# A rebuilt prologue in an early-fusion transformer layer: split load counters, half of the images patched later, and V of the first image from its patches

## The chip, the cores and the metric

The kernel runs on one core of a Trainium2 chip. The core has TensorE (PE, with a queue PEld for its weight loads), VectorE (DVE), ScalarE (ACT), GpSimd (POOL) and SyncE (SP), which issues most of the transfers. The engines follow their own instruction streams and wait for each other only at semaphores. The metric is the device time of one execution in microseconds, as the median of several runs.

## The reference

```python
h = tok(x, W, b, pos)                      # 8 images 224x224, 7x7 patches: (8, 1024, 49) @ W.T + b + pos
h = concatenate([h, txt], axis=1)          # 77 text tokens: 1101 tokens per batch, D = 256
# attention: one head of width 256, float32
n = layernorm(h); q, k, v = n @ Wq.T + bq, n @ Wk.T + bk, n @ Wv.T + bv
row_mask = (q[:, :, 0] != 0) & (k[:, :, 0] != 0)
prob = softmax(where(mask, q @ k.T / 16, -1e9)); prob = where(mask, prob, 0)
h = h + (prob @ v) @ Wo.T + bo
# a mixture of 8 experts (256 -> 512 -> 256), 2 of them chosen per batch, gelu, layer norm; added to h
h = h + ffn(layernorm(h), Wr, br, W1, b1, W2, b2, gamma, beta)
```

## The kernel before, in words

All eight batches are held in SBUF (Z, nine tiles of 128 tokens per batch, three chunks of three tiles). Work in full precision is done on TensorE in three products of a high part and a low part in the type fp32r (names ending in `_hi` and `_lo`); the split takes one instruction on ScalarE (high) and one on VectorE or GpSimd (low). Order and waits are written by hand: each engine has its own program, and semaphores count.

The weights are folded once: `A` = Wq.T Wk stands for q and k together (`queries` makes G = A x, `scores_of` multiplies G with x), and `fold` holds Wv.T Wo.T and three columns for the masks. `cm` is the mean row by which `fold` is centred.

The **prologue** runs from the start to the first `turn_probs` (L1428). It is serial in this order. SyncE issues 17 transfers; thirteen of them count on one semaphore (`ld_w`), and GpSimd (L498), VectorE (L825) and TensorE (L1216) wait for all thirteen, the position table among them, before anything is done with a weight. Meanwhile both halves of the images are split in two and turned, 64 transposes of 128x98, and VectorE and ScalarE each copy half of the turned groups away (`patch_views`). Then the weights are folded, one step after another; then the patches of batch 0 are embedded (L1268, L1269), the mean row is made (L1383), and for each chunk the tokens are normalised, turned, split, and multiplied by the folded V weights with 6 products per tile (`values`, L1278). `pos_values` (L1372) makes the product of the position table and `fold` (tile VP), with which the V of batches 1 to 7 comes from the patches in 2 products per tile. At last come the queries of chunk 0, the scores of its first tile (L1414), their maximum (`shift`, L939 to L943) and the exponentials (L655).

The **loop** has one body per chunk, 24 in all. In it TensorE turns the probabilities (`turn_probs`), makes the next scores, attends, and in between embeds, turns and projects the same chunk of the next batch; the order of these is the same in each body. GpSimd does the small steps of the layer norms (`ln1_and_bo`, `ln2_sum`). The expert stage follows.

```python
pe.wait_ge(ld_w, 16 * 13)                       # L1216; the same wait on GpSimd (L498) and VectorE (L825)
exp_tile(0, 0, 0)                               # L676, ScalarE: the last step that the loop waits for
```

## Time and profile before

| what | value |
|---|---|
| median of 3 runs | 1130.47 us (1128.1 to 1131.28) |
| the profiled execution | 1130.84 us, of which its span is 1129.3 us |
| TensorE busy over the span | 1096.2 us (97%) |
| first `turn_probs` starts at | 71.06 us |
| TensorE busy from 0 to 71.06 us | 50.40 us |
| TensorE busy from 97.11 to 680 us (loop) | 582.45 of 582.89 us |
| VectorE, ScalarE, GpSimd busy over the span | 915.3, 552.7, 465.8 us |

Times within the profile are counted from the start of its span. The span leaves out 1.54 us of the profiled execution. "Busy" counts an engine's instructions from start to end; TensorE's instructions overlap by their pipeline, so that a sum over instructions is above the time they take in a row.

### The profile page before, as it was taken

How to read it: one execution, taken by the hardware profiler on the slowest of the kernel's cores; microseconds unless marked ns; L12 is line 12 of the kernel's file. 1: busy time of each engine (PE TensorE's matmuls, PEld its weight loads, DVE VectorE, ACT ScalarE, POOL GpSimd, SP SyncE). 2: the span in 40 equal slices, each digit the busy share in tenths (PEclk: the TensorE clock that was granted, in tenths of full speed). 3: DMA queues.
4: the chain of work that ended last, by engine and by line, in shares of the span. 5: the costliest groups of instructions: out<-in, count | busy, mean ns of one | idle time of the engine just before them, and what ended most of it. 6: DMA issues, size and time to landing. Idle time of an engine off the chain costs nothing.

```text
span 1129.3 us, 21751 instructions
## 1 busy us (share of the span) xinstructions
PE 1096.2 (97%) x7938; PEld 1077.8 (95%) x7938; DVE 915.3 (81%) x2327; ACT 552.7 (49%) x1160; POOL 465.8 (41%) x786
## 2 busy tenths in 40 slices
PE   6789999999999999999999998999999999999998
PEld 6689999999999999999999998899999999999997
DVE  5758888888888888888888655788888898888885
ACT  3234434344434434443344334676676766766752
POOL 4414334433433334433343233654445454453541
PEclk9899999999999999999999998999999999999999
DMA  5000000000000000000000001403031221303000
GB/s 167 1 1 1 1 1 1 1 2 1 1 2 1 1 1 1 2 1 1 2 1 2 1 1 40 139 30 110 17 109 35 92 94 37 106 29 97 29 27 27
DMA packets 39420, 34.28 MB, mean 30 GB/s; under 512 B 12483, under 2 KB 35219, under 8 KB 39315
## 3 DMA queue, kind: packets, MB, share of 16 engines
q1 hardware_dynamic: 39315, 32.91, 9.3%
q8 instruction: 63, 1.03, 0.4%
q14 instruction: 42, 0.34, 0.1%
HBM read 23.88 MB, written 9.02 MB: 29 GB/s over the span
## 4 chain that ended last, share of the span: by engine, by line
PE 91%; DVE 4%; DMA 2%; POOL 1%; SPq 1%; issue 1%; ACT 0%; DVEq 0%; POOLq 0%; ACTq 0%
PE ps L1262 40%; PE ps L1338 21%; PE ps L1551 17%; PE ps L1201 9%; PE ps L1284 1%; DMA posb<-in_L_tok_pos 1%; PE ps L1268 1%; DVE h_lo L1080 1%; PE ps L1269 1%; DMA w_raw<-in_L_ffn_W 1%; PE ps L1285 1%; POOL w_hi L589 1%; DVE w_lo L1057 0%; PE ps L1372 0%; POOL x2s L576 0%
## 5 line engine op out<-in xcount | busy, mean ns | idle before, releaser
L1338 PE MATMUL ps<-V_hi,PT_hi 128*128 128x256 f32 (+3 forms) x648 | 183.1, 283 | 1.1 <-DVE PT_lo L1011 1.1
L1338 PE MATMUL ps<-V_hi,PT_lo 128*128 128x256 f32 (+3 forms) x648 | 182.9, 282 | 0.0
L1338 PE MATMUL ps<-V_lo,PT_hi 128*128 128x256 f32 (+3 forms) x648 | 182.7, 282 | 0.0
L655 ACT ACTIVATE probs<-ps,smax 128x1101 f32<-128x1101 f32 (+1 forms) x72 | 85.0, 1181 | 169.9 <-DVE smax L943 169.9
L1551 PE MATMUL ps<-w_hi,h_hi 128*128 128x256 f32 (+1 forms) x576 | 166.2, 289 | 1.9 <-DVE h_lo L1080 1.6
L1551 PE MATMUL ps<-w_hi,h_lo 128*128 128x256 f32 (+1 forms) x576 | 161.7, 281 | 0.0
L1551 PE MATMUL ps<-w_lo,h_hi 128*128 128x256 f32 (+1 forms) x576 | 161.2, 280 | 0.0
L769 ACT ACTIVATE gel<-ps,b_sb 128x384 f32<-128x384 f32 (+1 forms) x192 | 106.6, 555 | 103.7 <-PE ps L1262 83.1
L1262 PE MATMUL ps<-xT_hi,G_hi 128*128 128x368 f32 (+1 forms) x432 | 149.0, 345 | 1.3 <-DVE G_lo L928 1.3
L1080 DVE TENSOR_TENSOR h_lo<-gel,h_hi 128x384 fp32r<-128x384 f32 (+1 forms) x192 | 122.9, 683 | 27.4 <-ACT h_hi L772 27.4
L1262 PE MATMUL ps<-xT_lo,G_hi 128*128 128x368 f32 (+1 forms) x432 | 142.9, 331 | 0.0
L1262 PE MATMUL ps<-xT_hi,G_lo 128*128 128x368 f32 (+1 forms) x432 | 142.8, 331 | 0.0
L1262 PE MATMUL ps<-xf_hi,w_hi 128*128 128x384 f32 (+1 forms) x384 | 127.6, 332 | 1.3 <-DVE w_lo L1052 1.3
L1262 PE MATMUL ps<-xf_lo,w_hi 128*128 128x384 f32 (+1 forms) x384 | 127.4, 332 | 0.0
L1262 PE MATMUL ps<-xf_hi,w_lo 128*128 128x384 f32 (+1 forms) x384 | 127.3, 331 | 0.0
L523 POOL TENSOR_SCALAR ve<-mv 128x1 f32<-128x1 f32 (+1 forms) x72 | 16.0, 222 | 257.0 <-DVE mv L973 257.0
L1338 PEld LDWEIGHTS ps<-V_hi,PT_hi 128*128 128x128 f32 (+3 forms) x648 | 120.1, 185 | 1.3 <-DVE PT_lo L1011 1.3
L1338 PEld LDWEIGHTS ps<-V_lo,PT_hi 128*128 128x128 f32 (+3 forms) x648 | 120.5, 186 | 0.0
L1338 PEld LDWEIGHTS ps<-V_hi,PT_lo 128*128 128x128 f32 (+3 forms) x648 | 120.4, 186 | 0.0
L1011 DVE TENSOR_TENSOR PT_lo<-ps,PT_hi 128x384 fp32r<-128x384 f32 x216 | 106.1, 547 | 13.2 <-ACT PT_hi L686 13.0
L939 DVE TENSOR_REDUCE smax<-ps 128x1 f32<-128x1101 f32 (+1 forms) x72 | 93.5, 1299 | 20.9 <-PE ps L1262 20.9
L1551 PEld LDWEIGHTS ps<-w_hi,h_hi 128*128 128x128 f32 (+1 forms) x576 | 105.6, 183 | 2.9 <-DVE h_lo L1080 2.2
(212 smaller groups left out, 2829.6 us busy)
## 6 DMA issues: line engine op xcount, KB each, us to landing
w_raw<-in_L_ffn_W SPq DMA_DIRECT2D x31, 512.0 KB, 5.4
out<-yb SPq DMA_DIRECT2D x64, 128.0 KB, 1.7
b_raw<-in_L_ffn_b SPq DMA_DIRECT2D x16, 128.0 KB, 5.8
img<-in_x SPq DMA_DIRECT2D x2, 784.0 KB, 5.2
posb<-in_L_tok_pos SPq DMA_DIRECT2D x1, 1024.0 KB, 9.6
Z<-in_txt SPq DMA_DIRECT2D x1, 616.0 KB
out<-yb SPq DMA_DIRECT2D x8, 77.0 KB
w_raw<-in_L_ffn_W SPq DMA_DIRECT2D x2, 256.0 KB, 2.9
```

Source lines behind the costliest of these rows:

```text
L523: pool.tensor_scalar(ve2[0:r, j:j + 1], mv2[0:r, j, 1:2], EPS, None, ALU.add).then_inc(ve2_done, 1)
L589: pool.tensor_scalar(w2_at(w2_hi, 0, k), w2_at(w2_raw, 0, k), route_w[:, k:k + 1], None, ALU.mult).then_inc(w2_hid, 1)
L655: act.activation(probs[0:r, 0:S].rearrange("p (a b) -> p a b", b=SW), scores[0:r], ACT.Exp, bias=smax[0:r, j, 2:3], scale=SCALE, accum_out ...
L769: act.activation(gel[:, f % 4, 0:w], ps[:, f % 4, 0:w], ACT.Gelu, bias=b1_sb[:, b * NF + f:b * NF + f + 1]).then_inc(gelu_done, 1)
L939: dve.reduce_max(smax[0:r, j, 0:1], scores[0:r], AX_XY).then_inc(max_done, 1)
L1011: dve.tensor_tensor(PT_lo[:, s, :].rearrange("p a b -> p (a b)"), ps[:, TB[u], 0:CW], PT_hi[:, s, :].rearrange("p a b -> p (a b)").bitcast ...
L1080: dve.tensor_tensor(h_lo[:, slot(c, f), 0:w], gel[:, f % 4, 0:w], h_hi[:, slot(c, f), 0:w].bitcast(F32), ALU.subtract).then_inc(h_lod, 1)
L1201: return pe.transpose(dst[:, 0:rows], src[0:rows], ident[0:rows, 0:rows])
L1262: m = pe.matmul(dst, lhs[a][h], rhs[r][h], start=(n == 0), stop=(n == 3 * DH - 1))
L1268: pe.matmul(ps[:, bank, 0:D], p, wt_hi[:], start=True, stop=False)
L1338: m = pe.matmul(ps[0:r, OB, 0:D], PT[0:kr, kt, 0:r], v_at(V, b, kt, kr), start=(n == 0), stop=(n == 3 * NT - 1))
L1551: ins = pe.matmul(y_psum(j, r), H[:, slot(c, f), j * P:j * P + r], w2_at(W, b, k)[:, q * D:(q + 1) * D], start=(i == 0), stop=(i == 3 * NF ...
```

## The change

Six things change. Apart from the last, they lie before the loop or in its first nine bodies.

1. Each load counts on its own semaphore. Wo and Wv are issued first, then the first image block; Wq, Wk and the three bias columns are issued by ScalarE, ahead of its other work. The position table comes in two halves, and GpSimd adds the token bias to each half by itself.
2. Only the block of the first four images is split and turned in the prologue (32 transposes in four quarters, copied away by VectorE and ScalarE in turn). The block of the last four is split by GpSimd into free rows of Z, and turned four columns at a time at the end of the bodies 0 to 7 of the loop; ScalarE copies each group away, and the next body's `embed` waits for it.
3. Folding stands between these: Wo is turned and Wv folded before the images, the three columns behind them, A behind the embedding.
4. V of the eight patch tiles of batch 0 comes from the patches with 2 products per tile and VP, as in the later batches; VP is copied tile by tile. Only the ninth tile, with the text, keeps its 6 products, and these stand in body 0.
5. In the prologue ScalarE takes several copies from VectorE and normalises chunks 1 and 2; GpSimd makes the low part of V of the eight patch tiles, and adds `bo` to the nine tiles behind that.
6. `vf` has three buffers instead of two; `value_sum` waits for the low part of V three tiles back (`v_lo`); the mask columns are made in `token_info`, apart from the low part.

The place of the first steps on TensorE, before (images first, then all the weights):

```order
L1201 MATMUL ps<-ident,imp 98x128 x64
L1219 MATMUL ps<-ident,wo_sb 128x128 x4
L1223 MATMUL ps<-ident,wt_sb 98x128 x2
L1227 MATMUL ps<-wk_sb,wq_sb 128x256 x4
L1233 MATMUL ps<-woT,wv_sb 128x256 x4
L1239 MATMUL ps<-ident,wq_sb 128x1
```

and now:

```order
L1358 MATMUL ps<-ident,wo_sb 128x128 x4
L1365 MATMUL ps<-woT,wv_sb 128x256 x4
L1370 MATMUL ps<-ident,wt_sb 98x128 x2
L1352 MATMUL ps<-ident,imp 98x128 x32
L1385 MATMUL ps<-ident,wq_sb 128x1
```

The turning of Wo, the product of Wv and Wo and the turning of the patch weights went ahead of the images, 32 of the 64 image transposes left this place, and the product of Wq and Wk moved behind the embedding.

The first steps of ScalarE, before (`imp` and `Z_r` are the image split and the patches):

```order
L615 ACT_TABLE_LOAD
L615 ACTIVATE imp<-img 128x32x49
L619 ACTIVATE Z_r<-ps 98x32x4 x32
L660 ACTIVATE Z<-ps 128x260
L639 ACTIVATE Z<-ps 128x512 x2
L625 ACTIVATE xT_hi<-ps 128x2x128 x3
```

and now:

```order
L701 DMA wq_sb<-in_L_attn_Wq 128x2x256
L701 DMA wk_sb<-in_L_attn_Wk 128x2x256
L704 DMA bcol<-in_L_attn_bq 128x2x1
L704 DMA bcol<-in_L_attn_bk 128x2x1
L704 DMA bcol<-in_L_attn_bv 128x2x1
L761 ACT_TABLE_LOAD
L761 ACTIVATE woT<-ps 128x512
L764 ACTIVATE imp<-img 128x16x49
L767 ACTIVATE fold<-ps 128x2x256
L732 ACTIVATE Z_r<-ps 98x32x8
```

Five transfers stand ahead of all else, the copy of the turned Wo comes before the image, and the patches are copied in four larger pieces instead of 32.

GpSimd around its first layer norm in the prologue, before (`ve` and `rs` are the norm's two steps, `Z<-Z,bo_row` adds `bo` to a tile, `fold` is centred):

```order
L545 TENSOR_SCALAR br_row<-br_row 8x8
L510 TENSOR_SCALAR ve<-mv 128x3
L512 TENSOR_TENSOR rs<-ve,half_neg 128x3
L516 TENSOR_TENSOR Z<-Z,bo_row 128x256 x3
L549 TENSOR_TENSOR fold<-fold,Z 128x520
```

and now, from the end of the third chunk's layer norm (`nm`) to the first layer norm of the loop (`ve`):

```order
L620 TENSOR_SCALAR nm<-mv,rs 128x1 x3
L623 TENSOR_TENSOR WV_lo<-fold,WV_hi 128x520
L627 TENSOR_SCALAR Z_r<-img 128x8x49 x4
L631 TENSOR_TENSOR Z_r<-img,Z_r 128x8x49 x4
L634 TENSOR_TENSOR V_lo<-vf,V_hi 128x256 x8
L582 TENSOR_TENSOR Z<-Z,bo_row 128x256 x8
L582 TENSOR_TENSOR Z<-Z,bo_row 77x256
L573 TENSOR_SCALAR ve<-mv 128x3
```

The additions of `bo` left the chunks' layer norms and stand in one row, behind the low part of the V weights, eight steps on the second image block and eight low parts of V; the loop's first layer norm stands behind all of them.

The diff, cut to its core:

```diff
+        def second_image(g):
+
+            rows = Z_r[:, (4 + g) * NT:(4 + g) * NT + 4, :].rearrange("p t d -> p (t d)").rearrange(
+                "p (j x) -> p j x", x=P)
+            return (rows[:, :, 0:PD].rearrange("p j (r k) -> p j r k", r=PATCH),
+                    rows[:, :, PD:KD].rearrange("p j (r k) -> p j r k", r=PATCH),
+                    img[:, 1, :].rearrange("p (r j k) -> p j r k", r=PATCH, j=SIDE)[:, g * JQ:(g + 1) * JQ])
...
+        def second_column(j):
+
+            rows = Z[:, (4 + j // JQ) * NT:(4 + j // JQ) * NT + 4, :].rearrange("p t d -> p (t d)")
+            return rows[:, (j % JQ) * P:(j % JQ) * P + KD]
...
+        VB0 = (AUX, OB, T0, AUX, OB, T0, AUX, OB, AUX)
...
-            for g in range(2):
+            for w_dram, w_sb, done in ((Wo, wo_sb, ld_wo), (Wv, wv_sb, ld_wv)):
+                sp.dma_start(w_sb[:], w_dram.rearrange("(h p) d -> p h d", p=P)).then_inc(done, 16)
...
+            load_image(0)
...
+                sp.dma_start(wt_sb[:, :, twice, :], Wt.rearrange("(h p) k -> p h k", p=P)).then_inc(ld_wt, 16)
+            sp.dma_start(bt_row[:], bt.partition_broadcast(P)).then_inc(ld_bt, 16)
+            load_pos(0)
+            load_pos(1)
...
+            load_image(1)
...
-            pool.wait_ge(ld_w, 16 * 13)
...
+            pool.wait_ge(ld_bt, 16)
+            for k in range(2):
+                half = posb[:, k * NIT // 2:(k + 1) * NIT // 2, :]
+                pool.wait_ge(ld_pos[k], 16)
+                pool.tensor_tensor(half, half, bt_row[:].unsqueeze(1).to_broadcast([P, NIT // 2, D]), ALU.add
+                                   ).then_inc(posb_done, 1)
+            pool.wait_ge(ld_bias, 48)
...
+            pool.wait_ge(wv_hi, 1)
+            pool.tensor_tensor(WV_lo[:], fold[:], WV_hi[:].bitcast(F32), ALU.subtract).then_inc(wv_lo, 1)
+            pool.wait_ge(ld_img[1], 16)
+            for g in range(4):
+                hi, lo, raw_img = second_image(g)
+                pool.tensor_scalar(hi, raw_img, 1.0, None, ALU.mult).then_inc(im1_hi, 1)
+            for g in range(4):
+                hi, lo, raw_img = second_image(g)
+                pool.wait_ge(im1_hi, g + 1)
+                pool.tensor_tensor(lo, raw_img, hi.bitcast(F32), ALU.subtract).then_inc(im1_lo, 1)
+            for T in range(NIT):
+                pool.wait_ge(v_hi, T + 1)
+                pool.tensor_tensor(v_at(V_lo, 0, T, P), vf[:, T % TC, 0:D], v_at(V_hi, 0, T, P).bitcast(F32), ALU.subtract
+                                   ).then_inc(v_lo, 1)
+            for c in range(NC):
+                add_bo(0, c)
...
+            for w_dram, w_sb in ((Wq, wq_sb), (Wk, wk_sb)):
+                act.dma_start(w_sb[:], w_dram.rearrange("(h p) d -> p h d", p=P)).then_inc(ld_qk, 16)
+            with nc.allow_non_contiguous_dma("three bias vectors laid on partitions, once"):
+                for n, b_dram in enumerate((bq, bk, bv)):
+                    act.dma_start(bcol[:, n, :], b_dram.rearrange("(h p) -> p h", p=P)).then_inc(ld_bias, 16)
...
+            def normal1(c):
+                act.wait_ge(nm1_done, c * TC)
+                for j in range(TC):
...
+                    act.activation(xn[0:r, j, :], z_at(i, r), ACT.Identity, bias=nm1[0:r, i:i + 1], scale=rs1[0:r, i:i + 1]
+                                   ).then_inc(xn_ready, 1)
...
+            def take_group(g):
+                act.wait_ge(im1_ready, g + 1)
+                dst, src = group_view(g)
+                act.activation(dst, src, ACT.Copy).then_inc(im1_done, 1)
...
+            act.wait_ge(wot_turned, 1)
+            act.activation(woT[:].rearrange("p h d -> p (h d)"), ps[:, 6, :], ACT.Copy).then_inc(wot_done, 1)
+            act.wait_ge(ld_img[0], 16)
+            hi, lo, raw_img = first_image(1)
+            act.activation(hi, raw_img, ACT.Copy).then_inc(lay_hi[1], 1)
...
+            split_chunk(0)
+            normal1(1)
...
+            act.wait_ge(centred, 1)
+            act.activation(WV_hi[:], fold[:], ACT.Copy).then_inc(wv_hi, 1)
+            copy_VP(0, 0)
+            copy_VP(1, 1)
...
+            normal1(2)
+            copy_VP(2, 0)
+            copy_VP(3, 1)
+            split_chunk(2)
+            copy_VP(4, 0)
+            copy_VP(5, 1)
+            for T in range(4):
+                split_v(0, T // TC, T % TC)
+            copy_VP(6, T1)
             exp_tile(0, 0, 0)
-            copy_VP(2, (AUX, OB))
-            copy_VP(3, (T1, T2))
+            copy_VP(7, T2)
+            for T in range(4, NT):
+                split_v(0, T // TC, T % TC)
+            act.wait_ge(im1_lo, 4)
...
+                        if b * NC + c < NG1:
+                            take_group(b * NC + c)
...
+            def take_quarter(q):
+                dve.wait_ge(q_ready, q + 1)
+                for dst, src in quarter_views(q):
+                    dve.tensor_copy(dst, src).then_inc(ev_dve, 1)
+
+            take_quarter(0)
+            dve.wait_ge(wtt_ready, 1)
+            dve.tensor_copy(wt_hi[:], ps[0:KD, 6, 0:D]).then_inc(wt_first, 1)
+            dve.wait_ge(wt_first, 1)
+            dve.tensor_tensor(wt_lo[:], ps[0:KD, 6, 0:D], wt_hi[:].bitcast(F32), ALU.subtract).then_inc(wt_done, 1)
+            take_quarter(2)
...
+            def add_pair(k):
+                dve.wait_ge(h_ready, 2 * k + 2)
+                dve.wait_ge(posb_done, 1 + k // 2)
+                dve.tensor_tensor(Z[:, 2 * k:2 * k + 2, :].rearrange("p t d -> p (t d)"), ps[:, 2 + k, :],
+                                  posb[:, 2 * k:2 * k + 2, :].rearrange("p t d -> p (t d)"), ALU.add).then_inc(h_done, 2)
...
             def value_sum(b, c, j, bank):
...
+                if t >= TC:
+                    dve.wait_ge(v_info, 3 * (t - 2))
+                    dve.wait_ge(v_lo, min(t - 2, NT))
                 dve.wait_ge(v_ready, t + 1)
...
+                    dve.wait_ge(vp_done, NIT if b else c * TC + j + 1)
+                    dve.wait_ge(rs1_done, b * NC + c + 1)
...
+            sum_of(0)
+            sum_of(1)
+            low_chunk(2)
+            info_of(0)
+            info_of(1)
+            sum_of(2)
+            info_of(2)
+            sum_of(3)
+            info_of(3)
             shift(0, 0, 0)
+            for T in range(4, 7):
+                sum_of(T)
+                info_of(T)
+            sum_of(7)
+            sum_of(8)
+            low_v(0, 2, 2)
...
+                        if b == 0 and c == 0:
+                            info_of(7)
+                            info_of(8)
...
-                            low_v(b + 1, c, 1)
-                            low_v(b + 1, c, 2)
+                            for n in (1, 2):
+                                token_info(b + 1, c, n)
+                                low_v(b + 1, c, n)
...
+            pe.wait_ge(ld_wo, 16)
...
+            pe.wait_ge(ld_wv, 16)
+            pe.wait_ge(wot_done, 1)
...
+            pe.wait_ge(ld_wt, 32)
...
+            for q in range(4):
+                pe.wait_ge(lay_lo, 1 + q // 2)
+                if q == 3:
+                    pe.wait_ge(ev_dve, 2)
+                for k in range(JQ):
+                    m = turn(ps[0:KD, QB[q] + k // 4, (k % 4) * P:(k % 4 + 1) * P],
+                             imp[:, q * JQ + k].rearrange("p a k -> p (a k)").bitcast(F32), P)
+                m.then_inc(q_ready, 1)
+            pe.wait_ge(wt_done, 1)
+            pe.wait_ge(ld_qk, 32)
+            pe.wait_ge(ld_bias, 48)
...
+                    if b:
+                        pe.wait_ge(staged, (b - 1) * NC + c + 1)
+                    p = pst[:, j * P:(j + 1) * P] if b else patches(0, (c * TC + j) * P, P)
...
+            pe.wait_ge(wt_done, 1)
+            pe.wait_ge(ev_dve, 4)
+            pe.wait_ge(ev_act, 3)
+            for T in range(4):
+                embed(0, T, 2 + T // 2, (T % 2) * D)
+            pe.wait_ge(fold_done, 1)
+            pe.wait_ge(cols_done, 1)
...
+            pe.wait_ge(ev_act, 4)
+            turn_pos(0, 0)
+            turn_pos(1, 1)
+            pe.wait_ge(cm_copied, 1)
+            for hd in range(DH):
...
+            pe.wait_ge(h_done, NIT)
...
+            pos_values(0, 0)
+            pe.wait_ge(vp_copied, 4)
+            pos_values(1, 1)
+            pe.wait_ge(xt_lo, TC)
+            turn_chunk(1)
+            pe.wait_ge(a_lo, 1)
+            pe.wait_ge(vb_done, 2)
             queries(0, 0)
+            pe.wait_ge(vp_done, 1)
+            pos_values(2, 0)
+            pe.wait_ge(vp_done, 2)
+            pos_values(3, 1)
+            pe.wait_ge(g_lo, DH)
+            values_of(0)
+            values_of(1)
+            pe.wait_ge(xt_lo, 2 * TC)
+            turn_chunk(2)
+            pe.wait_ge(vp_done, 3)
+            pos_values(4, 0)
+            pe.wait_ge(vp_done, 4)
+            pos_values(5, 1)
+            pe.wait_ge(xt_lo, 2 * TC + 1)
+            values_of(2)
+            for T in (3, 4):
+                pe.wait_ge(v_f, T - 2)
+                values_of(T)
+            pe.wait_ge(vp_done, 6)
             scores_of(0, 0, 0)
-            pos_values(2, (AUX, OB))
-            pe.wait_ge(ws_done, 1)
-            pos_values(3, (T1, T2))
-            pe.wait_ge(vp_done, NIT // 2)
+            pe.wait_ge(v_f, 3)
+            values_of(5)
+            pos_values(6, T1)
+            pe.wait_ge(v_f, 4)
+            values_of(6)
+            pos_values(7, T2)
+            pe.wait_ge(v_f, 5)
+            values_of(7)
...
-                turn_probs(b, c, 0, [[(v_f, pn - 1)], [(v_f, pn)], []])
+                if m == 0:
+                    turn_probs(b, c, 0, [[(v_f, 6)], [(vp_done, NIT)], []])
+                    pe.wait_ge(v_f, 7)
+                    values_of(8)
+                else:
+                    turn_probs(b, c, 0, [[(v_f, pn - 1)], [(v_f, pn)], []])
                 scores_of(b, c, 1)
+                if m == 0:
+                    pe.wait_ge(v_f, NT)
                 if has_next:
+                    if 0 < m <= NG1:
+                        pe.wait_ge(im1_done, m)
...
+                    if m < NG1:
+                        pe.wait_ge(v_f, pn + 1)
+                        pe.wait_ge(im1_lo, 4)
+                        for k in range(4):
+                            i = turn(ps[0:KD, AUX, k * P:(k + 1) * P], second_column(4 * m + k), P)
+                        i.then_inc(im1_ready, 1)
```

## Rows read from the trace of the kernel before

**Rows 1.** The first line of the page.

```profile
span 1129.3 us, 21751 instructions
```

**Rows 2.** Windows: length, busy us (instructions) of PE, PEld, DVE, ACT, POOL, PEclk, DMA share, GB/s.

```profile
0.00:71.06 71.06, 50.40 (x293) 45.00 (x293) 42.13 (x144) 22.11 (x65) 23.55 (x37) 0.93 0.22 67
8.29:19.10 10.81, 9.80 (x64) 9.29 (x64) 7.03 (x32) 6.83 (x33) 3.40 (x1) 1.00 0.81 208
28.50:34.00 5.50, 5.46 (x21) 4.96 (x22) 4.02 (x14) 0.00 (x0) 1.15 (x2) 0.50 0.00 1
71.06:97.11 26.05, 26.05 (x193) 26.02 (x193) 20.40 (x56) 10.41 (x23) 7.56 (x14) 1.00 0.01 2
97.11:680.00 582.89, 582.45 (x4299) 573.02 (x4298) 484.98 (x1439) 237.38 (x524) 224.83 (x428) 1.00 0.00 1
```

**Rows 3.** Timeline of PE in the first body: start us, length us, line, count [idle before].

```profile
71.06 1.20 PE L1201 MATMUL ps<-ident,probs 128*128 128x128 f32 x9 [0.78 <-ACT VP L643]
72.01 0.42 PE L1262 MATMUL ps<-xT_hi,G_hi 128*128 128x368 f32 x1
...
83.11 0.82 PE L1201 MATMUL ps<-ident,xn 128*128 128x128 f32 x6
```

**Rows 4.** The chain that ended last: start us, length us, what.

```profile
9.51 9.59 DMA posb<-in_L_tok_pos
```

**Rows 5.** Timeline of DVE: the split of the first image and the first patches.

```profile
5.33 0.98 DVE L808 CAST imp<-img 128x1568 fp32r<-128x1568 f32 x1 [5.33 <-DMA img<-in_x]
6.35 1.79 DVE L810 TENSOR_TENSOR imp<-img,imp 128x1568 fp32r<-128x1568 f32 x1
9.38 0.88 DVE L814 CAST Z_r<-ps 98x128 fp32r<-98x128 f32 x4 [1.25 <-PE ps L1201]
11.09 0.88 DVE L814 CAST Z_r<-ps 98x128 fp32r<-98x128 f32 x4 [0.82 <-PE ps L1201]
```

**Rows 6.** Windows without engines: length, PEclk, DMA share, GB/s.

```profile
4.00:6.00 2.00, 1.00 1.02 408
```

**Rows 7.** Timeline of SP, the issue of two of the bias columns.

```profile
5.47 0.48 SPq L398 DMA_DIRECT2D bcol<-in_L_attn_bq  x1
6.00 1.07 SPq L398 DMA_DIRECT2D bcol<-in_L_attn_bk  x1
```

**Rows 8.** Timeline of ACT: its table load and the first exponentials.

```profile
0.80 1.28 ACT L615 ACT_TABLE_LOAD   x1 [0.80 <-PEq L1586]
...
68.75 1.18 ACT L655 ACTIVATE probs<-ps,smax 128x1101 f32<-128x1101 f32 x1 [5.97 <-DVE smax L943]
```

**Rows 9.** Timeline of PE in the prologue.

```profile
19.86 1.89 PE L1227 MATMUL ps<-wk_sb,wq_sb 128*128 128x256 f32 x8
...
23.31 0.28 PE L1239 MATMUL ps<-ident,wq_sb 128*128 128x1 f32 x2
...
25.91 1.11 PE L1250 MATMUL ps<-woT,bbc 128*128 128x256 f32 x4
...
63.48 0.44 PE L1262 MATMUL ps<-xT_hi,G_hi 128*128 128x368 f32 x1 [1.32 <-DVE G_lo L928]
...
66.62 3.67 PE L1372 MATMUL ps<-fold,Z 128*128 128x260 f32 x16
```

**Rows 10.** Timeline of DVE, two sums for V in the first body.

```profile
95.60 0.42 DVE L900 TENSOR_TENSOR vf<-ps,VP 128x260 f32<-128x260 f32 x1
...
97.33 0.15 DVE L915 TENSOR_SCALAR q_zero<-vf 128x1 f32<-128x1 f32 x1
```

**Rows 11.** Groups of POOL by shape: count | busy us, mean ns | idle before.

```profile
L516 POOL TENSOR_TENSOR Z<-Z,bo_row 128x256 f32<-128x256 f32 x64 | 49.0, 791 | 27.9 <-DVE xn L882 27.9
...
L589 POOL TENSOR_SCALAR w_hi<-w_raw,route_w 128x1024 fp32r<-128x1024 f32 x2 | 6.1, 3080 | 12.0 <-DMA w_raw<-in_L_ffn_W 12.0
...
L495 POOL TENSOR_TENSOR imp<-img,imp 128x1568 fp32r<-128x1568 f32 x1 | 3.4, 3402 | 7.4 <-ACT imp L615 7.4
...
L501 POOL TENSOR_SCALAR bbc<-ones,bcol 128x128 f32<-128x128 f32 x4 | 2.4, 615 | 6.8 <-DMA posb<-in_L_tok_pos 6.8
```

More of the change, by code:

```diff
@@ new lines, in _ @@
+            act.wait_ge(ld_img[0], 16)
+            hi, lo, raw_img = first_image(1)
+            act.activation(hi, raw_img, ACT.Copy).then_inc(lay_hi[1], 1)
+            act.wait_ge(wv_folded, 1)
+            act.wait_ge(c_fold, 1)
+            act.activation(fold[:, :, 0:D], ps[:, 7, :].rearrange("p (h d) -> p h d", h=DH), ACT.Copy).then_inc(fold_done, 1)
+            for q in (1, 3):
+                for part in range(2):
+                    take_quarter(q, part)
+            act.wait_ge(cols_ready, 1)
@@ new lines, in _ @@
+            for hd in range(DH):
+                for he in range(DH):
+                    m = pe.matmul(ps[:, 7, hd * D:(hd + 1) * D], wq_sb[:, he, hd * P:(hd + 1) * P], wk_sb[:, he, :],
+                                  start=(he == 0), stop=(he == DH - 1))
+            m.then_inc(a_ready, 1)
+            pe.wait_ge(posb_done, 2)
+            pe.wait_ge(vp_copied, 1)
+            turn_pos(2, 0)
+            pe.wait_ge(vp_copied, 2)
+            turn_pos(3, 1)
+            pe.wait_ge(c_bbc, 4)
@@ new lines, in _ @@
+            pe.wait_ge(gb_done, 1)
+            for he in range(DH):
+                pe.matmul(ps[:, 6, 0:D], bbc[:, 1, he, :], woT[:, he, :], start=(he == 0), stop=(he == DH - 1))
+            for he in range(DH):
+                m = pe.matmul(ps[:, 6, D:D + 1], bbc[:, 0, he, :], bcol[:, 1, he:he + 1],
+                              start=(he == 0), stop=(he == DH - 1))
+            m.then_inc(brow_ready, 1)
+            pe.wait_ge(h_done, NIT)
+            turn_chunk(0)
+            pe.wait_ge(centred, 1)
```

457 lines of the change are left out of this document (208 added, 249 removed).

## The prediction

> **What bounds the kernel now.** I read the page's first line for the span, 1129.3 us [rows 1], then busy time by stage: from 97.11 to 680 us TensorE is busy for 582.45 of 582.89 us, and in the first body for all of its 26.05 us [rows 2]. In the loop nothing can be gained but by taking instructions from TensorE, and whatever starts the loop earlier ends the kernel as much earlier. Before the first `turn_probs` at 71.06 us [rows 3] TensorE is busy for 50.40 of 71.06 us [rows 2]: 20.7 us of waiting are there to be had, and some of the work. The chain of waits names the largest: the position table, issued at 9.51 us, lands 9.59 us later, at 19.1 us [rows 4], and all work on weights waits for it, since thirteen loads share a semaphore.
>
> The TensorE rows then give its speed. In the first transposes VectorE's groups follow each other from 9.38 to 11.09 us [rows 5], with eight transposes of 128 columns between: 0.213 us each. In the loop nine take from 71.06 to 72.01 us [rows 3], 0.106 us each. So TensorE begins at half speed, 1.2 GHz. From 28.5 to 34 us the clock column itself reads 0.50, behind a stretch of one-column products, and 21 instructions of embedding and mean row take 5.46 us [rows 2].
>
> **The change, step by step.** I follow the new chain to the first `turn_probs`, with durations of before.
>
> *The first image.* It landed at 5.33 us [rows 5]; the DMA engines were full meanwhile (share 1.02, 408 GB/s [rows 6]). Wo and Wv, 512 KB, now stand ahead of it on its queue, Wq and Wk, as much, on ScalarE's. 512 KB more at 408 GB/s are 1.3 us, 1024 KB are 2.6 us: 6.6 to 7.9 us. The engines are full either way, so I take 7.6.
>
> *Its split.* Half of the 0.98 and half of the 1.79 us [rows 5]: the first half is ready at 9.0 us.
>
> *ScalarE's five issues.* No row shows one. On SyncE the bias columns took 0.48 and 1.07 us [rows 7]; five make 2.4 to 5.4 us, from 0.8 us on. I take the mean, 3.9, and 1.28 for the table load that now follows [rows 8]: ScalarE is free at 6.0 us, at the ends 4.5 or 7.5.
>
> *Wv product.* Wo has landed by then and is turned; ScalarE copies it by 6.6 us. Eight instructions of 256 columns take 1.75 us warm [rows 9] and 3.5 at half speed: 10.1, with the patch weights' two turns 10.5 us. So the issues and TensorE are late here, not the image. The first quarter runs at half speed (8 x 0.213 = 1.7), three more at 0.95 (8 x 0.106 and the gaps): 15.0 us. By four copies of 128 elements in 0.88 us [rows 5] a quarter is copied away in at most 1.8, and two engines take turns, so that the fourth quarter isn't held up.
>
> *Columns*, 23.31 to 25.91 us before [rows 9]: 2.6 us, to 17.6. *Embedding and mean row*: 5.4 us as before, at half speed, since the one-column products stand ahead of them again: 23.0; warm they would take 2.7.
>
> *Positions, A, bias row, chunk 0*: 22 turns (2.3), 1.75 for A, 1.3 for the row: 28.4 us. *Patch weights, two position tiles, chunk 1, queries*: a position tile has four instructions, 3.67 / 16 x 4 = 0.92 us [rows 9]. 0.92 + 1.84 + 0.65 + 2.2 (12 of 384 columns by the scores' rate) = 5.6: 34.0. *Four position tiles, five V tiles, chunk 2*: 3.7 + 1.2 + 0.65 = 5.5: 39.5 us. A patch tile of V has 2 products now instead of 6; the 32 products of 0.12 us that go, 3.9 us, are gone for good.
>
> *Scores*, 63.48 to 66.62 us before [rows 9]: 3.14, to 42.65. From their end to the exponentials, 66.62 [rows 9] to 68.75 us [rows 8], are 2.1, the maximum: 44.8; the exponentials end at 46.0. But `turn_probs` now waits for the sixth V sum, two sums behind the maximum on VectorE. Two take 95.60 to 97.33 us [rows 10], 0.87 each; with mask columns 2.0 us: **the first turn starts at 46.7 us.** *Body 0*: nine turns to 47.7, a wait for the seventh sum, six products of the ninth tile, 0.7: the next scores start at 48.5 us, against 72.01 [rows 3]. **Gain so far 23.5 us.**
>
> *The loop* gets four turns in each of eight bodies, 32 x 0.106 = **3.4 us** on TensorE, which is full. The copy of each group, some 0.6 us, goes to ScalarE, busy for 10.41 of 26.05 us [rows 2]; it stands behind the copies of V and ahead of the next high parts, while TensorE is 0.43 us later too. I cost it at nothing; without that cover it is 0.6 a body, 4.8 us.
>
> *GpSimd* splits the second image, makes V's low parts and adds `bo` nine times, all behind the V weights, whose high part ScalarE has by 31.7 us (chunk 0's splits, three normalised tiles of 0.5, two copies of 0.6; an estimate). It has no row for a tensor_scalar of 392 elements with a constant: by the 128x1024 row, 3.0 ns an element, it takes 1.2 us; by the 128x128 row, 4.8 ns, 1.9 us; by the tensor_tensor on the same image, 2.2 ns, 0.85 us [rows 11]. I take 1.2, the nearest in operation and type. Then 1.3 + 4 x 1.2 + 4 x 0.85 + 0.8 gives V's first low part at 42.0 us. The fourth V sum waits for it, and the maximum stands behind that sum on VectorE: 43.1, some 0.4 us late. In body 0 V's last low part is at 50.2; nine additions of 0.79 [rows 11] and 1.2 for the layer norm end at 58.5. Batch 1 is turned at 83.11 - 23.5 = 59.6 us [rows 3], and three tiles of 0.5 are normalised before: some 0.5 late.
>
> **The sum.** 23.5 - 3.4 = 20.1; less 0.4 and 0.5, and 0.3 for ScalarE, 18.9 us. The profiled execution took 1130.84 us, 1.54 more than its span and 0.4 above the median: 1111.9 in its own terms, 1111.6 by the median, which I forecast.
>
> Here the clock column and the durations differ: the column reads 1.00 from 8.29 to 19.1 us [rows 2], where the first transposes run at half of the loop's rate [rows 3, 5]. By the Trainium skill, "TensorE: Matmul & The Clock Gate" (section "Part 1: The HAM clock gate"), the throttled clock is the default and activity releases it. The durations agree. By the column the Wv product and the first quarter would be warm and the sum 2.6 us lower, 1109; by the rule it stands.
>
> **Rivals.** *A, GpSimd holds the start.* With 1.9 us for the constant step and 0.3 more on each of the other twelve the first low part comes 4 to 5 us later, and maximum and loop with it: 1115 to 1117. For it: the row of 4.8 ns an element; against it: that row is short. "SBUF — State Buffer" of the Trainium skill (section "Who interferes with whom") says that a VectorE instruction with two SBUF inputs and a GpSimd one that reads SBUF exclude each other for the whole instruction. V's second sum step is of that kind, about 0.5 us; eight times that is 3.9 us: 1115.5. Against it stands the 791 ns mean of 64 additions in a loop where VectorE is busy for four fifths of the time [rows 2, 11].
>
> *B, the clock.* Each further stretch like 28.5 to 34 us [rows 2] costs 2.7 us: 1114 for one, 1117 for two. For it: TensorE has gaps until 10 us and at each wait for V; against it: in between it has hardly one. At half speed from 23 us up to the scores' end it would lose 19.7 us and all be as before.
>
> *C, the loop pays* 0.6 us a body on ScalarE: 1116. For it: ScalarE's high parts gate TensorE's attention; against it: ScalarE is idle for more than half of a body [rows 2].
>
> *D, slower.* The layer norm of batch 1 in body 0 stands on GpSimd behind 17 tile steps. TensorE waits for it from the point where they end 0.5 us later than I put them, and the kernel gets slower when they end 20 us later: when each takes 2.0 us instead of 0.8. At 2.3 us it is 1136. No 256-element row of GpSimd is above 0.8 [rows 11].
>
> *E, better*: TensorE warm all along and ScalarE free at 4.5 us, 6 us less: 1105.5.
>
> **Chances.** Forecast (1108 to 1114) 0.57, A 0.15, B 0.12, C 0.08, E 0.05, D 0.02, all cold 0.01. Together 1105 to 1120 leaves out some 2 in 10. A change of under 0.3%, 3.4 us, can't be told from none here. Faster 0.96, same 0.02, slower 0.02.
>
> **What would show it.** The first `turn_probs` at 45 to 49 us, TensorE waiting under 10 us before it; the image landing at 6.5 to 8 us; first transposes 0.21 us apart; a low clock over the embedding; the maximum right behind the scores; bodies 0 to 7 some 0.4 us longer than 26.05 and without TensorE waits. A first turn later than 53 us, or bodies over 27 us, would make the prediction wrong.

## The result and the profile after

The changed kernel takes 1115.73 us (median of 4 runs, 1115.23 to 1116.52); the kernel before, beside it, 1130.81 us. The ratio is 0.9874 with the interval 0.9861 to 0.9887: 14 us faster (1130.81 x 0.0126). The prediction said 1111.6 us, in a range from 1105 to 1120. The time lies in the range, but outside the likeliest case's own (1108 to 1114): of the 18.9 us forecast some 4.5 are missing, and this section and the ones behind it look for them.

The profiled execution of the changed kernel took 1116.12 us. The first line of its page, for [rows 1]:

```profile
span 1114.2 us, 21765 instructions
```

Windows of it, for [rows 2] (length, then busy us and instructions of PE, PEld, DVE, ACT, POOL; granted clock, DMA share, GB/s): the whole prologue, the embedding, from the fourth V sum to the first turn, from there to the next scores, and the loop from the third body on.

```profile
0.00:50.23 50.23, 38.58 (x223) 33.00 (x223) 28.21 (x80) 21.87 (x52) 28.68 (x49) 0.99 0.36 95
17.21:20.03 2.82, 2.82 (x22) 2.70 (x22) 2.02 (x5) 0.63 (x3) 2.63 (x2) 1.00 0.96 205
44.40:50.23 5.83, 2.53 (x12) 1.44 (x11) 5.29 (x17) 2.66 (x7) 3.00 (x5) 0.95 0.00 0
50.23:53.28 3.05, 3.05 (x15) 3.05 (x16) 2.79 (x10) 0.77 (x3) 1.86 (x3) 0.54 0.02 5
106.62:660.00 553.38, 552.88 (x4087) 544.21 (x4086) 466.94 (x1363) 227.26 (x501) 212.80 (x407) 1.00 0.01 1
```

TensorE now waits 11.65 of 50.23 us before the first turn, where it waited 20.7 of 71.06. The loop is as full as before. Between 44.40 and 50.23 us TensorE works for 2.53 us and VectorE for 5.29: there VectorE is the bound.

TensorE's timeline, for [rows 3, 9] (start us, length us, line, instruction, count, idle time before and what ended it). The last rows are the turns that begin bodies 1 and 8, and the last turns of the loop.

```profile
6.01 3.75 PE L1365 MATMUL ps<-woT,wv_sb 128*128 128x256 f32 x8 [0.78 <-ACT woT L761]
10.18 4.60 PE L1352 MATMUL ps<-ident,imp 128*98 128x128 f32 x32
14.61 0.28 PE L1385 MATMUL ps<-ident,wq_sb 128*128 128x1 f32 x2
27.25 1.00 PE L1352 MATMUL ps<-ident,xn 128*128 128x128 f32 x6 [2.37 <-DVE xn L1000]
40.71 0.34 PE L1400 MATMUL ps<-xT_hi,G_hi 128*128 128x368 f32 x1
45.59 0.39 PE L1423 MATMUL ps<-wvs_hi,Z_r 98*128 98x260 f32 x1 [0.56 <-DVE vf L1023]
48.69 0.39 PE L1423 MATMUL ps<-wvs_hi,Z_r 98*128 98x260 f32 x1 [1.71 <-DVE vf L1023]
50.23 2.15 PE L1352 MATMUL ps<-ident,probs 128*128 128x128 f32 x9 [1.03 <-DVE vf L1023]
53.28 0.33 PE L1400 MATMUL ps<-xT_hi,G_hi 128*128 128x368 f32 x1
61.84 1.20 PE L1352 MATMUL ps<-ident,probs 128*128 128x128 f32 x9 [1.40 <-ACT probs L757]
80.36 1.15 PE L1352 MATMUL ps<-ident,probs 128*128 128x128 f32 x9
266.19 1.15 PE L1352 MATMUL ps<-ident,probs 128*128 128x128 f32 x9
671.55 0.82 PE L1352 MATMUL ps<-ident,probs 77*128 77x77 f32 x9
```

The same two places in the kernel before, whose body 1 begins at 97.11 us [rows 2]:

```profile
280.80 1.21 PE L1201 MATMUL ps<-ident,probs 128*128 128x128 f32 x9
685.72 0.82 PE L1201 MATMUL ps<-ident,probs 77*128 77x77 f32 x9
```

So the lead over the kernel before is 20.83 us at the first turn (71.06 - 50.23), 18.73 at the next scores (72.01 - 53.28), 16.75 at body 1, 14.61 at body 8 and 14.17 at the last turn. Body 0 alone gives back 4.08 us (30.13 against 26.05), bodies 1 to 7 another 2.14.

GpSimd's timeline, for [rows 11]: `bbc`, the router's row, the first layer norm, the low part of the V weights, the second image's eight steps and V's low parts.

```profile
19.77 2.39 POOL L567 TENSOR_SCALAR bbc<-ones,bcol 128x128 f32<-128x128 f32 x4
24.17 0.23 POOL L611 TENSOR_SCALAR br_row<-br_row 8x8 f32<-8x8 f32 x1 [2.02 <-DMA wr_sb<-in_L_ffn_Wr]
24.48 0.24 POOL L573 TENSOR_SCALAR ve<-mv 128x3 f32<-128x3 f32 x1
33.64 1.31 POOL L623 TENSOR_TENSOR WV_lo<-fold,WV_hi 128x520 fp32r<-128x520 f32 x1 [0.45 <-ACT WV_hi L795]
34.92 4.85 POOL L627 TENSOR_SCALAR Z_r<-img 128x392 fp32r<-128x392 f32 x4
39.72 4.08 POOL L631 TENSOR_TENSOR Z_r<-img,Z_r 128x392 fp32r<-128x392 f32 x4
43.76 3.06 POOL L634 TENSOR_TENSOR V_lo<-vf,V_hi 128x256 fp32r<-128x256 f32 x4
```

The router's row has nothing to do with the prologue, but it stands in GpSimd's program before the first layer norm and waits 2.02 us for the last load; TensorE then waits 2.37 us for the first normalised tile. The load is issued at 14.34 us, after SyncE has stood at the issue of a 0.5 KB row for 6.54 us (columns as before):

```profile
5.96 6.54 SPq L465 DMA_DIRECT2D v_bias<-in_L_attn_bq  x1
14.34 0.38 SPq L470 DMA_DIRECT2D wr_sb<-in_L_ffn_Wr  x1
```

How much of the 2.02 us this issue costs isn't shown: the DMA engines were at a share of 0.70 or more in every two-us stretch from 6 to 20 us, so the load had other transfers beside it as well.

ScalarE also waits for GpSimd's chain. It normalises the second chunk behind the first one's layer norm, and only then copies the high part of the V weights, for which GpSimd waits in turn:

```profile
31.12 1.58 ACT L739 ACTIVATE xn<-Z,nm,rs 128x256 f32<-128x256 f32 x3 [2.46 <-POOL nm L620]
```

VectorE's timeline, for [rows 5, 10], and the first exponentials on ScalarE, for [rows 8]: the first image, the fourth V sum's two steps, the maximum, steps of the next two sums, and the maximum of the second tile in body 0.

```profile
8.54 0.57 DVE L945 CAST imp<-img 128x784 fp32r<-128x784 f32 x1 [8.54 <-DMA img<-in_x]
44.58 0.43 DVE L1020 TENSOR_TENSOR vf<-ps,VP 128x260 f32<-128x260 f32 x1 [2.10 <-POOL V_lo L634]
45.05 0.49 DVE L1023 SCALAR_TENSOR_TENSOR vf<-vf,rs,v_bias 128x260 f32<-128x260 f32 x1
45.95 1.29 DVE L1062 TENSOR_REDUCE smax<-ps 128x1 f32<-128x1101 f32 x1
47.68 0.43 DVE L1020 TENSOR_TENSOR vf<-ps,VP 128x260 f32<-128x260 f32 x1
49.12 0.43 DVE L1020 TENSOR_TENSOR vf<-ps,VP 128x260 f32<-128x260 f32 x1
49.59 0.49 DVE L1023 SCALAR_TENSOR_TENSOR vf<-vf,rs,v_bias 128x260 f32<-128x260 f32 x1
58.10 1.29 DVE L1062 TENSOR_REDUCE smax<-ps 128x1 f32<-128x1101 f32 x1
```

```profile
47.72 1.18 ACT L757 ACTIVATE probs<-ps,smax 128x1101 f32<-128x1101 f32 x1 [1.46 <-DVE smax L1066]
```

The fourth sum waits 2.10 us for V's first low part, the maximum stands behind it, and the sums follow each other at 1.44 us. The exponentials are done at 48.9 us, but the first turn waits for the sixth sum, until 50.1.

### The profile page after: what moved, and what is told of

The parts are those of the page before. It is cut to its first block, busy times and chain, and to the rows that moved or that the text cites. A ratio compares the mean times of both kernels' runs of the same rounds, so it can differ in the third digit from the quotient of the medians.

```text
span 1114.2 us, 21765 instructions
## 1 busy us (share of the span) xinstructions
PE 1088.0 (98%) x7906; PEld 1069.7 (96%) x7906; DVE 915.0 (82%) x2280; ACT 557.0 (50%) x1158; POOL 478.9 (43%) x810
## 3 DMA queue, kind: packets, MB, share of 16 engines
q8 instruction: 63, 1.03, 0.4%
## 4 chain that ended last, share of the span: by engine, by line
PE 88%; DVE 5%; POOL 2%; issue 1%; DMA 1%; ACT 0%; SPq 0%; DVEq 0%; POOLq 0%
PE ps L1400 39%; PE ps L1478 20%; PE ps L1747 18%; PE ps L1352 9%; DVE h_lo L1231 1%; PE ps L1423 1%; DMA w_raw<-in_L_ffn_W 1%; PE ps L1406 1%; PE ps L1407 1%; PE ps L1424 1%; POOL w_hi L676 1%; DVE smax L1062 0%; POOL Z_r L627 0%; DVE w_lo L1208 0%; POOL Z_r L631 0%
## 5 line engine op out<-in xcount | busy, mean ns | idle before, releaser
L589 POOL TENSOR_SCALAR ve<-mv 128x1 f32<-128x1 f32 (+1 forms) x72 | 15.9, 221 | 261.8 <-DVE mv L1096 261.8
L688 POOL TENSOR_SCALAR ve<-mv 128x1 f32<-128x1 f32 (+1 forms) x72 | 22.2, 309 | 208.7 <-DVE mv L1244 208.7
```

The lines of the kernel that those rows point to most:

```text
L589: pool.tensor_scalar(ve2[0:r, j:j + 1], mv2[0:r, j, 1:2], EPS, None, ALU.add).then_inc(ve2_done, 1)
L688: pool.tensor_scalar(ve3[0:r, j:j + 1], mv3[0:r, j, 1:2], EPS, None, ALU.add).then_inc(ve3_done, 1)
```

## The experiments

All times are medians of 4 to 12 runs beside runs of the kernel before on the same chip; the ratio to those is what is compared. "First turn" and "last turn" are those of the loop in the profiled execution, "body 1" is the start of its first turn; the last turn leaves the expert stage out.

| kernel | us | ratio to before (interval) | first turn | body 1 | last turn |
|---|---|---|---|---|---|
| changed | 1115.73 | 0.9874 (0.9861 to 0.9887) | 50.23 | 80.36 | 671.55 |
| e5, the same again | 1116.13 | 0.9871 (0.9852 to 0.9889) | 50.84 | 80.65 | 671.87 |
| e1, second image late | 1118.28 | 0.9898 (0.9880 to 0.9915) | 46.78 | 81.30 | 672.46 |
| e2, router's row late | 1114.83 | 0.9861 (0.9843 to 0.9879) | 48.51 | 78.02 | 669.23 |
| e3, both | 1116.83 | 0.9886 (0.9868 to 0.9903) | 45.66 | 80.17 | 671.35 |
| e4, V from the tokens | 1111.68 | 0.9842 (0.9822 to 0.9862) | 48.22 | 76.48 | 667.28 |
| e6, sums of one step | 1111.64 | 0.9830 (0.9814 to 0.9846) | 48.46 | 77.63 | 668.15 |
| e7, e4 and e2 | 1111.34 | 0.9828 (0.9814 to 0.9843) | 47.68 | 75.30 | 666.16 |
| e8, image turns twice | 1119.85 | 0.9901 (0.9886 to 0.9917) | 51.24 | 81.16 | 675.44 |
| e9, three tiles from patches | 1110.27 | 0.9809 (0.9784 to 0.9833) | 46.07 | 74.07 | 664.57 |
| e10, before with its own counter | 1128.07 | 0.9972 (0.9958 to 0.9986) | 70.50 | 96.57 | 685.14 |

**Does GpSimd's order hold the start?** e1 moves the second image's eight steps behind V's low parts and three additions of `bo` (the two blocks of `img` change places, so that the second isn't overwritten early, and the wait for these steps goes from ScalarE's prologue to VectorE's body 0); e2 moves the router's row; e3 does both.

```diff
 # e2, GpSimd
-            pool.wait_ge(ld_rows, 16 * 3)
-            pool.tensor_scalar(br_row[:], br_row[:], -1.0, None, ALU.mult).then_inc(br_neg, 1)
             ln1(0, 0)
...
+            pool.wait_ge(ld_rows, 16 * 3)
+            pool.tensor_scalar(br_row[:], br_row[:], -1.0, None, ALU.mult).then_inc(br_neg, 1)
             for T in range(NIT):
                 pool.wait_ge(v_hi, T + 1)
 # e1, GpSimd, behind the V_lo steps
-            for c in range(NC):
-                add_bo(0, c)
+            add_bo(0, 0)
+            pool.wait_ge(ld_img[1], 16)
+            for g in range(4):
+                hi, lo, raw_img = second_image(g)
+                pool.tensor_scalar(hi, raw_img, 1.0, None, ALU.mult).then_inc(im1_hi, 1)
...
             def body(b, c, has_next):
                 if has_next:
                     ln1(b + 1, c)
+                    if b == 0 and c == 0:
+                        add_bo(0, 1)
+                        add_bo(0, 2)
                     add_bo(b + 1, c)
```

e1: 

> The changed kernel (1115.7 us) with GpSimd's eight steps on the second image moved behind V's eight low parts and the first three additions of bo (the two image blocks change places in their buffer, so that nothing of it is overwritten early). Theory, GpSimd's order holds the start: the fourth V sum no longer waits 2.10 us for V's first low part, the maximum starts at 43.9 instead of 45.95 us, the first turn at 48.2 instead of 50.23 us: 1113.7 us. Rival, the pace of VectorE's sums (1.45 us each) and TensorE's own work would hold the start at the same place anyway: 1115.4 to 1116. Second rival, the steps only move into body 0 and delay its layer norm: 1116 to 1118.

e2: 

> The changed kernel with GpSimd's negation of the router's bias row, which waits 2.02 us for the last load, moved from before the first layer norm to before V's low parts. Theory: the first normalised tile, for which TensorE waits 2.37 us, comes 2.3 us earlier, and with it every later step of GpSimd's chain; first turn at 48.0 us instead of 50.23: 1113.4 us. Rival, something else sets the chain from there on (V's low parts behind the second image stay where they are, or the text's load): under 0.5 us, 1115.3 to 1116.

e3: 

> Both edits together. Theory: the two waits lie one behind the other on one chain, so their gains add, 2.3 + 2.0 = 4.3 us, 1111.4 us, first turn at 46 us, which is where the prediction had it. Rival: one hides the other, and the sum is no more than the larger of the two, 1113.4 us.

e2 did as the theory said in the trace: the wait of TensorE for the first normalised tile is gone, the first turn comes 1.7 us earlier and the last 2.3. (One of its sums took 0.6 us longer by a step of 1.10 us, which e5 has too and the first profile has not, see the last section; against e5 it is 2.3 and 2.6 us.) The medians show 0.9 us, less than the theory's 2.3, and the intervals overlap.

e1 and e3 moved the first turn by 3.5 and 4.6 us and gained nothing at the end; neither of the two times that e3's expectation offers came. Some 1.5 of e1's 3.5 us are luck: its last load came earlier (the router's row at 22.62 us, not 24.17). The other 2 us and e2's 2.3 make 4.3, so in e3, where this load plays no part, the gains do add at the first turn. In e1 body 0 takes 34.5 us instead of 30.13. TensorE's and then GpSimd's timeline there:

```profile
64.22 0.41 PE L1355 MATMUL ps<-ident,xn 128*128 128x128 f32 x2 [2.92 <-DVE xn L1001]
```

```profile
50.99 2.31 POOL L582 TENSOR_TENSOR Z<-Z,bo_row 128x256 f32<-128x256 f32 x3
53.27 4.84 POOL L632 TENSOR_SCALAR Z_r<-img 128x392 fp32r<-128x392 f32 x4
58.08 3.87 POOL L636 TENSOR_TENSOR Z_r<-img,Z_r 128x392 fp32r<-128x392 f32 x4
62.03 0.24 POOL L573 TENSOR_SCALAR ve<-mv 128x3 f32<-128x3 f32 x1
```

The next batch's layer norm (`ve`) stands behind the second image, VectorE waits for it and TensorE for VectorE. This is the prediction's slower rival at work, brought about by moving the steps: an earlier first turn is worth nothing if GpSimd has the same work left when body 0 comes to its layer norm. The second rival of e1's expectation came (1118.3 us, just above its 1116 to 1118).

**Is V from the patches worth its 32 products?** e4 undoes this part alone, e6 keeps it and leaves the sums' second step out, e7 is e4 with e2's edit, and e5 is the changed kernel beside them.

```diff
 # e4
         def from_patches(b, c, j):
-            return c * TC + j < NIT
+            return b > 0 and c * TC + j < NIT
...
 # e6, in value_sum, for b == 0
                     dve.tensor_tensor(vf[0:r, j, :], ps[0:r, bank, 0:VW], VP[0:r, c * TC + j, :], ALU.add
-                                      ).then_inc(v_sum, 1)
+                                      ).then_inc(v_f, 1)
-                    dve.wait_ge(v_sum, b * NIT + c * TC + j + 1)
-                    dve.scalar_tensor_tensor(out=vf[0:r, j, :], in0=vf[0:r, j, :],
-                                             scalar=rs1[0:r, c * TC + j:c * TC + j + 1],
-                                             in1=v_bias[0:r, :], op0=ALU.mult, op1=ALU.add).then_inc(v_f, 1)
```

e4: 

> The changed kernel with one part undone: V of batch 0's eight patch tiles from the normalised tokens again, 6 products a tile instead of 2, and a sum of one step instead of two. By the prediction's term (32 products of 0.12 us that are gone for good): 3.9 us slower, 1119.6 us. Theory: TensorE waits 3.3 us for V sums before the first turn, and five tiles' products alone, 2.4 us, stand ahead of the scores, while VectorE's sums get 0.47 us shorter each, so that the first turn stays within 0.7 us of 50.2: 1115 to 1116.5 us.

e5: 

> The changed kernel once more, beside the three that follow, so that differences of one or two us are taken within one set: 1114.5 to 1117 us if nothing drifts. Its second profile also says which of the first one's waits are fixed: the wait for the last load, 2.02 us in the first, should lie between 0.7 and 2.1 us, and the clock over the embedding, 1.00 in the first, is open.

e6: 

> The changed kernel with the second step of batch 0's eight V sums (times the row's scale, plus the bias) left out, so that V of batch 0 is not right; products and waits stay. Theory, VectorE's pace of two-step sums (1.45 us a tile) is what TensorE waits for between the scores and the first turn: the sums take about 0.95 us each, the first turn comes 1 to 1.5 us earlier and at full clock, and body 0 is 1 to 1.5 us shorter: 1112 to 1113.5 us, with the two products a tile kept. Rival, the gain of the kernel with V from the tokens came from its earlier loads or another place: no change, 1115 to 1116.5.

e7: 

> V of batch 0 from the normalised tokens, and the router's bias row negated later: the two edits that made the changed kernel faster, together. Theory: TensorE is busy without a gap from 10 to 48 us when V comes from the tokens, so the earlier layer norm is worth only what the first edit had by luck of its loads, 0 to 1 us: 1111 to 1112 us. Rival, the gains add (3.9 and 0.9 us): 1110.5 us or less.

e5 repeats the changed kernel within 0.4 us, the wait for the last load is 1.86 us and the clock over the embedding 1.00 again. e4 refutes the prediction's term and goes beyond the theory: the 32 products put back make the kernel faster, by 0.3% of the time before (the intervals just touch). Part of e4's profile is luck: its last load came 1.8 us earlier (the router's row at 22.38 us). e7, where this load plays no part, is 4.8 us faster than e5 in the same set. It has e2's edit too, so what V from the patches costs alone is read from e7 against e2: 3.5 us by the medians, 3.1 at the last turn, with intervals that touch at one end. VectorE's sums and the first turn in e7:

```profile
44.03 1.30 DVE L1062 TENSOR_REDUCE smax<-ps 128x1 f32<-128x1101 f32 x1 [0.83 <-PE ps L1400]
45.70 0.42 DVE L1027 TENSOR_TENSOR vf<-ps,v_bias 128x260 f32<-128x260 f32 x1
46.53 0.42 DVE L1027 TENSOR_TENSOR vf<-ps,v_bias 128x260 f32<-128x260 f32 x1
```

```profile
36.00:47.68 11.68, 11.68 (x80) 11.21 (x80) 7.44 (x31) 5.14 (x14) 8.28 (x11) 1.00 0.02 4
47.68 1.14 PE L1352 MATMUL ps<-ident,probs 128*128 128x128 f32 x9
```

A sum now follows the other in 0.83 us instead of 1.44, and TensorE is busy for all of 36.00 to 47.68 us, with the products where it had waited for sums. It begins the first turn without a wait and at full clock: nine turns in 1.14 us, not 2.15. e6 shows that it is the second step, not the products: with 2 products a tile and one step, it is 4.5 us faster than e5 in the same set, with the last load at the same time in both (24.16 and 24.15 us) and intervals clear of each other. There the sums follow at 0.92 us:

```profile
46.97 0.43 DVE L1020 TENSOR_TENSOR vf<-ps,VP 128x260 f32<-128x260 f32 x1
47.89 0.43 DVE L1020 TENSOR_TENSOR vf<-ps,VP 128x260 f32<-128x260 f32 x1
```

Eight steps of 0.49 us are 3.9 us; against e5 the first turn comes 2.4 us earlier (48.46), body 1 3.0, the last turn 3.7, of which 0.6 is the long step that e5 had. e6's expectation, 1112 to 1113.5, gave the edit too small a gain; it counted the steps behind the scores alone.

**Where does the second step cost nothing?** e9 is e7 with the first three tiles from the patches again.

```diff
         def from_patches(b, c, j):
-            return b > 0 and c * TC + j < NIT
+            return c * TC + j < (NIT if b else TC)
...
```

> As the kernel with V from the tokens and the router's row late (1111.3 us), but the first three of batch 0's tiles take V from the patches again, 2 products a tile and a sum of two steps. Theory, the second step of a sum costs time only where VectorE is what TensorE waits for, behind the scores; the first three sums lie ahead of the scores' end, beside TensorE's work, so there the 12 products saved on TensorE (1.4 us) count and the steps do not: first turn at 46.3 to 47 us instead of 47.68, 1110 to 1110.7 us. Rival, a two-step sum costs the same everywhere (0.49 us each on the path): 1111.3 us or more.

```profile
46.07 1.20 PE L1352 MATMUL ps<-ident,probs 128*128 128x128 f32 x9
```

First and last turn come 1.6 us earlier than in e7, 12 products of 0.12 us, as the theory has it; the medians differ by 1.1 us, which the intervals don't separate. It is the fastest version here, 5.5 us below the changed kernel by the medians and 7 by the ratios, and its interval lies clear of that kernel's.

**What do the turns in the loop cost?** e8 issues each of the 32 twice (`for k in (0, 1, 2, 3, 0, 1, 2, 3)`).

> The changed kernel with each of the 32 image turns in bodies 0 to 7 issued twice, to the same place, so that only TensorE's time doubles. By the prediction's term, 32 x 0.106 = 3.4 us: 1119.1 us. By the growth of bodies 1 to 7 in the trace, 0.31 us each: 2.4 us, 1118.1. Rival, the turns fall into waits of TensorE and cost nothing: 1115.7.

It is 3.7 us slower than e5; the last turn moves by 3.57 us, but 0.40 of these are there at the first turn already, ahead of the doubled turns. The 3.17 us left are 0.10 for each turn, so the prediction's 3.4 us holds. Bodies 1 to 7 of the changed kernel grew by only 2.14 us, 0.31 each instead of 0.43; what gave the rest back isn't known.

**Was the table's wait the largest?** e10 gives the position table a semaphore of its own in the kernel before, and changes nothing else (`ld_w` counts to 12, GpSimd's addition waits for `ld_p`).

> The kernel before (1130.4 us) with one part of the change alone: the position table counts on a semaphore of its own, and only the addition of the token bias waits for it; the order of the loads and of all work stays. Theory, the wait for the table, 9.59 us long in the chain, ends only 1.05 us after TensorE has turned the images, and the folding follows on VectorE and GpSimd step by step: 0.5 to 1.5 us faster, 1129 to 1130 us. Rival, as the chain of waits ranks it, the table holds all work on weights for much of its 9.59 us: 1121 to 1127 us.

It is 0.28% faster, 1.6 to 4.8 us by the interval, though its profiled execution, at 1130.33 us above its median, shows 0.56 at the first turn. The first work on a weight starts at 17.02 us there instead of 19.14, and everything is 2.2 us earlier until the last turns of the table; then TensorE runs at a granted clock of 0.57 where the kernel before had 1.00 (windows of e10, then of before, four us from the start of these turns):

```profile
55.80:59.80 4.00, 3.96 (x15) 3.43 (x16) 0.20 (x2) 1.20 (x2) 0.00 (x0) 0.57 0.00 0
```

```profile
58.07:62.07 4.00, 4.00 (x24) 3.58 (x24) 0.47 (x3) 1.67 (x3) 0.00 (x0) 1.00 0.00 0
```

The image turns of both (e10, then before):

```profile
8.28 8.90 PE L1203 MATMUL ps<-ident,imp 128*98 128x128 f32 x64 [8.28 <-DVE imp L812]
```

```profile
8.29 9.81 PE L1201 MATMUL ps<-ident,imp 128*98 128x128 f32 x64 [8.29 <-DVE imp L810]
```

So the 9.59 us in the chain stand for 2.1 us at the first weight, and 0.9 of these came from image turns that ran faster in this execution (8.90 us instead of 9.81 for all 64): the chain says what came last, and TensorE had work until 1.05 us before that. The theory's mechanism held; the median moved more than its 0.5 to 1.5 us, and what the rest is stays open.

## Why the prediction was right, and where it was wrong

| step | predicted us | changed kernel us |
|---|---|---|
| first image landed | 7.6 | 8.5 |
| Wv product done | 10.1 | 9.7 |
| quarters turned | 15.0 | 14.6 |
| columns done | 17.6 | 17.2 |
| embedding and mean row done | 23.0 | 20.0 |
| chunk 0 turned | 28.4 | 28.1 |
| scores start, end | 39.5, 42.65 | 40.7, 43.7 |
| V's first low part | 42.0 | 44.5 |
| maximum starts | 43.1 | 45.95 |
| first turn | 46.7 | 50.23 |
| next scores | 48.5 | 53.28 |

*Held.* The direction, the range, and, but for the embedding, TensorE's own chain up to the scores, within 1.2 us. The image landed 0.9 us later than said, past the bound of 7.9, but TensorE's row shows no wait for it: the Wv product hid it, as said. That product ran at half the later rate (3.75 us, where eight products of this size took 1.89 in the kernel before [rows 9]), as the prediction had it by the durations and against the clock column. Turns in the loop cost what was said (e8), TensorE was busy for all of 61.84 to 266.19 us, and no cost of ScalarE's copies is seen, since bodies 1 to 7 grew by less than the turns alone.

*Signs that did not come.* The prediction named what would show it. The first turn at 50.23 us and 11.65 us of waiting lie outside its 45 to 49 and its 10, the clock over the embedding wasn't low, and the maximum did not follow the scores at once (43.7 to 45.95). Body 0, with 30.13 us, is over the 27 us that would by its own words make it wrong. So the range held, which was wide, and the account behind it held only in part.

*Where the lead went.* Of 23.5 us forecast at the next scores 18.73 were there: 3.5 are missing at the first turn and 1.25 between it and the next scores. Behind these the lead fell by 4.56 us to the last turn, and the forecast's terms (3.4, 0.4, 0.5, 0.3) make 4.6. That the two agree is luck in part: 1.98 of the 4.56 went in body 0, most of it in a wait that no term has.

*The embedding* ran at full clock in this execution, 2.8 us instead of 5.4. The 3 us were lost again at once, since TensorE then waited 2.37 us for GpSimd. In e2, over the same stretch, the clock was 0.55, and GpSimd's chain came no later for it: from its first layer norm to the low part of the V weights it took 9.2 us in both (24.48 to 33.64 us, and 21.91 to 31.10):

```profile
17.21:20.03 2.82, 2.82 (x13) 2.42 (x12) 2.49 (x8) 0.39 (x1) 2.82 (x3) 0.55 0.87 239
```

*The step that failed first* is GpSimd's: "all behind the V weights, whose high part ScalarE has by 31.7 us". It was there at 33.6. The estimate counted ScalarE's work and left out that ScalarE waits for GpSimd's layer norm of the next chunk (2.46 us), and GpSimd for the last load (2.02 us) before that. So the low part came 1.9 us late, and V's first low part 0.6 more because the eight image steps took 8.8 us instead of 8.2. e2, which takes the wait for the load away, shows it: the high part is there at 31.1 us,

```profile
31.10 1.32 POOL L621 TENSOR_TENSOR WV_lo<-fold,WV_hi 128x520 fp32r<-128x520 f32 x1 [0.44 <-ACT WV_hi L795]
```

V's first low part at some 42.1 us, as predicted, and the first turn, at 48.51, is still 1.8 us later than predicted; the rest is VectorE's, below. The constant step itself was priced rightly: 4.85 / 4 = 1.21 us. So V's first low part was 2.5 us late, half of rival A's 4 to 5, and the time is rival A's; but its reason, a slow constant step, was not what happened.

*The step that failed by sign* is V from the patches: "the 32 products of 0.12 us that go, 3.9 us, are gone for good". They were weighed on TensorE alone. Each of these tiles got a second step on VectorE, 0.49 us, and the sums behind the scores are what TensorE waits for (2.53 of 5.83 us busy). The prediction had seen the first turn wait for the sixth sum, and priced two sums at 2.0 us; they took 2.4, behind a maximum that was 2.9 late. e7 against e2 shows that the whole trade loses some 3 us, where the prediction had it gain 3.9; e6 shows that the second steps alone cost some 4, and e9 that the trade pays for the first three tiles, whose sums VectorE makes while TensorE works.

*Body 0* was priced with 1.8 us from the first turn to the next scores and nothing behind it. It took 3.05 us at a clock of 0.54: behind waits of 1.71 and 1.03 us the nine turns take 2.15 us, while in e7, without these waits, they take 1.14 (and in e1, behind waits of 0.61 and 1.02 us, 1.17). Then TensorE waited 1.40 us more for the exponentials of the second tile, whose maximum VectorE began at 58.10 us, 1.76 after the end of the scores. By the Trainium skill, "TensorE: Matmul & The Clock Gate" (section "Part 1: The HAM clock gate"), the throttled clock is the default and activity releases it; these two kernels agree (0.54 behind the waits, 1.00 in e7's row without them). A wait in the prologue is thus paid more than once, and a bound on VectorE is not priced by TensorE's gaps alone.

*Not shown.* What each of the other parts brought by itself: turning only four images first, and the interleaved folding, were not undone. So most of the 14 us gained is explained by the sum and the trace, not by an experiment. Why SyncE stood 6.54 us at one issue was not tried; in every profile of the changed kernel and its variants, e1 to e9, it stood there for 6.08 to 6.92 us.
